# Scattering normed rows to expert regions inside the loop, with slot tiles loaded by register address

**Profile.** The page is one execution under the profiler, slowest core; times in us unless marked ns, Lnnn a source line. Parts: engine busy times, 40 slices in busy tenths (PEclk is TensorE's granted clock), DMA queues, the critical chain, the costliest instruction groups (busy, mean ns, idle before and its releaser), DMA issues. The chain is left out here.

```text
span 887.7 us, 17013 instructions
## 1 busy us (share of the span) xinstructions
PE 729.7 (82%) x4968; PEld 547.7 (62%) x4968; DVE 596.8 (67%) x1332; ACT 359.9 (41%) x686; POOL 408.9 (46%) x829
## 2 busy tenths in 40 slices
PE   2688899989797898898887522699999999948877
PEld 2576676656565666666555421567777777737767
DVE  4456877768666775686666434577777777747776
ACT  2125655545444454454456310233333333324443
POOL 2212433465556644664636686332223322227773
PEclk9757999969989887999785555699999999988999
DMA  4966767764556554654346600333333333348995
GB/s 124 139 87 102 120 120 125 125 108 82 104 104 108 92 100 97 108 96 81 67 153 252 260 12 1 101 119 131 126 126 128 134 129 127 120 160 258 309 295 176
DMA packets 83688, 115.54 MB, mean 130 GB/s; under 512 B 10113, under 2 KB 65969, under 8 KB 83473
## 3 DMA queue, kind: packets, MB, share of 16 engines
q1 hardware_dynamic: 75072, 88.37, 43.3%
q0 software_dynamic: 8528, 26.09, 9.8%
HBM read 57.76 MB, written 31.20 MB: 100 GB/s over the span
## 5 line engine op out<-in xcount | busy, mean ns | idle before, releaser
L841 DVE TENSOR_REDUCE neg_max<-scores 128x2 f32<-128x512 f32 x256 | 174.7, 687 | 124.1 <-PE scores L478 122.6
L558 ACT ACTIVATE probs<-scoresT 128x512 f32<-128x512 f32 x256 | 148.8, 597 | 176.5 <-PE scoresT L473 174.7
L1101 POOL DMA_INDIRECT rows<-token_rows,gather_idx x71 | 67.9, 956 | 151.6 <-PE xT_ps L1123 145.9
L473 PE MATMUL scoresT<-q_stack,k_stack 49*128 49x256 f32 x512 | 125.6, 349 | 9.4 <-DVE neg_max L841 3.5
L478 PE MATMUL scores<-k_stack,q_stack 48*128 48x256 f32 x512 | 126.6, 352 | 2.1 <-DVE neg_max L841 2.0
L473 PEld LDWEIGHTS scoresT<-q_stack,k_stack 49*128 49x128 f32 x512 | 82.5, 210 | 54.4 <-issue 28.2
L957 POOL TENSOR_TENSOR norm<-mv,eps 128x2 f32<-128x2 f32 x32 | 8.1, 254 | 179.3 <-DVE mv L641 169.1
L478 PEld LDWEIGHTS scores<-k_stack,q_stack 48*128 48x128 f32 x512 | 82.9, 211 | 4.4 <-DVE neg_max L841 3.3
L490 PE MATMUL quads_out<-probs,values 128*32 128x256 f32 x1024 | 83.1, 451 | 0.7 <-ACT probs L558 0.7
L989 POOL TENSOR_SCALAR token_hot<-consts,column_f 128x256 fp32r<-128x256 f32 x64 | 81.9, 1279 | 0.0
L1283 POOL DMA_INDIRECT pair<-hidden_rows,slot_idx x64 | 63.8, 997 | 38.9 <-DMA hidden_rows<-g 19.7
(11 more groups left out here) (178 smaller groups left out, 1773.8 us busy)
## 6 DMA issues: line engine op xcount, KB each, us to landing
hidden_rows<-g SPq DMA_DIRECT2D x71, 256.0 KB, 2.0
k_stack<-k_hi SPq DMA_DIRECT2D x64, 128.0 KB, 4.7
q_stack<-q_hi SPq DMA_DIRECT2D x64, 128.0 KB, 4.2
w_raw<-in_W1T SPq DMA_DIRECT2D x8, 1024.0 KB, 9.4
x_rows<-in_x SPq DMA_DIRECT2D x16, 256.0 KB, 5.3
ctxT<-in_ctxT SPq DMA_DIRECT2D x16, 256.0 KB, 5.3
k_stack<-k_lo SPq DMA_DIRECT2D x32, 128.0 KB, 4.6
q_stack<-q_lo SPq DMA_DIRECT2D x32, 128.0 KB, 5.2
```

The source lines that it names most:

```text
L473: return nc.tensor.matmul(st[:, h % 2, t * TOK:(t + 1) * TOK], stacked(ks, b, h, M_ROW + 1)[:, t * P:(t + 1) * P], stacked(qs, b, h, M_ROW ...
L558: nc.scalar.activation(probs[:, h % 8, :], st[:, h % 2, :], ACT.Exp).then_inc(s["exp_done"], 1)
L841: nc.vector.tensor_reduce(neg_max[:, :, col:col + 1], mx[:, h % 2, :].rearrange("p (t k) -> p t k", t=QT), AX.X, ALU.max, negate=True).the ...
L1101: nc.gpsimd.indirect_dma_start(out=rows[t % RING][:], out_offset=None, in_=io["rows"], in_offset=bass.IndirectOffsetOnAxis(ap=keep["gather ...
```

**Timings so far.**

| what | before |
|---|---|
| time, median of 3 runs | 887.23 us (880.45 to 894.64) |
| time of the profiled execution | 889.52 us |
| its span | 887.7 us |
| mean granted TensorE clock | 0.86 |
| PE busy | 729.7 us (82%) |
| DVE busy | 596.8 us (67%) |
| ACT busy | 359.9 us (41%) |
| POOL busy | 408.9 us (46%) |
| PE busy in 400 to 440 us | 34.89 us |
| PE busy in 500 to 560 us | 18.07 us (5.61 + 6.60 + 5.86) |
| PE busy in 640 to 700 us | 60.00 us |

**Reference program.**

```python
x = x + attention(_layernorm(x), ctx, ctx)          # q, k, v and output with biases bq, bk, bv, bo
y = _layernorm(x)
gate_scores = softmax(y @ Wg.T)                     # 8 experts
topk_val, topk_idx = top_k(gate_scores, 2); topk_val /= topk_val.sum() + 1e-9
for e in range(8):
    h = y @ W1[e].T + b1[e]                         # 256 -> 1024
    a, b = split(h, 2)
    out += ((a * sigmoid(b)) @ Wo.T + bo) * comb[..., e:e+1]
return x + out
```

**Modification.**

- v's bias is no longer added to v. Once, before the first batch, TensorE computes bv times Wo, and this is added to bo (`bo_all`). v is now copied by ScalarE at step 14; before, VectorE did it at step 15.
- `lists`, the one-hot tiles, their matmuls, the transposes and `gather_idx` are gone. GpSimd scatters the normed rows themselves, 128 at a time, by `dest_i` into the table `slot_rows` (regions are 128 rows longer); each of the 16 batches takes four scatters. The store of normed rows in token order is gone. `xn2` has five buffers.
- After routing, the sync engine reads each region's end from a tile into a register and stores 128 filler rows there.
- The expert block loads each slot tile with a plain DMA at an address from a register (`tile_row`), on the sync queue.
- GpSimd's two norms of an iteration share one chain for the reciprocal roots, stepped by a semaphore; before, each had its own, stepped by drains. The first norm's statistics move from step 14 to step 9.
- W1 has a new layout, hi beside lo for each expert, and its pieces are loaded and split at listed steps, from iteration 6 on; before, from iteration 16 on.

```diff
+    HIGH_AT = {(6, 5): (0, 0), (7, 5): (0, 1), (8, 5): (1, 0), (9, 5): (1, 1),
+               (15, 2): (2, 0), (15, 4): (2, 1), (15, 6): (3, 0), (15, 8): (3, 1), (15, 11): (4, 0), (15, 13): (4, 1),
+               (16, 14): (5, 0), (17, 0): (5, 1), (17, 1): (6, 0), (17, 7): (6, 1), (17, 8): (7, 0), (17, 9): (7, 1)}
+    LOW_AT = {(6, 7): (0, 0), (7, 7): (0, 1), (8, 7): (1, 0), (9, 7): (1, 1),
+              (15, 4): (2, 0), (15, 6): (2, 1), (15, 8): (3, 0), (15, 10): (3, 1), (16, 0): (4, 0), (16, 2): (4, 1),
+              (16, 15): (5, 0), (17, 4): (5, 1), (17, 5): (6, 0), (17, 7): (6, 1), (18, 3): (7, 0), (18, 4): (7, 1)}
...
         for i in ITERATIONS:
...
             if i == BATCH:
                 sp.wait_ge(s["scoresT_filled"], HEADS * (BATCH - 1))
-                load_w1(5, 6)
+                load_w1(5)
...
+            if i == W1_EARLY:
+                load_w1(0, 1)
...
-            if active(i - 3):
-                at_least(sp, s["xn2_done"], i - 3, 1, 1)
-                sp.dma_start(xn2_dram[i - 3], xn2[:]).then_inc(s["xn2_stored"], 16)
...
+            if i == BATCH - 2:
...
+                load_w1(2, 3)
             if i == BATCH - 1:
...
-                load_w1(0, 1, 2, 3, 4)
+                sp.wait_ge(s["scoresT_filled"], HEADS * (BATCH - 2))
+                load_w1(4)
...
+        sp.wait_ge(s["pad_row_set"], 1)
+        for e in range(EXPERTS):
+            row = sp.value_load(pad_row[0:1, e:e + 1], min_val=0, max_val=EXPERTS * REGION - P)
+            sp.dma_start(io["rows"][bass.ds(row, P), :], bo_all[:]).then_inc(s["padded"], 16)
         sp.wait_ge(s["x2_stored"], 16 * BATCH)
-        sp.wait_ge(s["xn2_stored"], 16 * BATCH)
+        sp.wait_ge(s["padded"], 16 * EXPERTS)
+        for p in range(2):
+            for half in range(2):
+                sp.wait_ge(placed[p][half], PLACE_DMAS * (BATCH // 4))
...
-                if step == 7 and pair_listed(i) is not None:
-                    list_tokens(i, *pair_listed(i))
...
+                if i == -LEAD and step == 14:
+                    pe.wait_ge(s["bv_wide_set"], KC)
+                    for c in range(KC):
+                        last = nc.tensor.matmul(misc[:, 2, 0:D], bv_wide[:, c, :], w_raw[:, WO, c, :],
+                                                start=(c == 0), stop=(c == KC - 1))
+                    last.then_inc(s["bo_moved"], 1)
...
-        turned = misc[:, RANK_BANK, 0:COLUMNS]
-        pe.wait_ge(s["lists_saved"], BATCH)
...
-        last.then_inc(s["slots_filled"], 1)
...
+                if step == 14 and active(i + LEAD):
+                    b = i + LEAD
+                    at_least(act, s["v_filled"], b, 1, 1)
+                    at_least(act, s["pv_filled"], b - VALUES, NQ, NQ)
+                    nc.scalar.activation(vals[b % VALUES][:, :, :, 0:HD],
+                                         bank("v").rearrange("p (t h e) -> p t h e", t=QT, e=HD),
+                                         ACT.Copy).then_inc(s["v_saved"], 1)
...
-                if step == 15 and active(i + LEAD):
-                    b = i + LEAD
-                    at_least(dve, s["v_filled"], b, 1, 1)
-                    at_least(dve, s["pv_filled"], b - VALUES, NQ, NQ)
-                    nc.vector.tensor_tensor(
-                        vals[b % VALUES][:, :, :, 0:HD],
-                        bank("v").rearrange("p (t h e) -> p t h e", t=QT, e=HD),
-                        bv_all[:].rearrange("p (h e) -> p h e", e=HD).unsqueeze(1).to_broadcast([P, QT, HEADS, HD]),
-                        ALU.add).then_inc(s["v_saved"], 1)
...
+        def place(p, half):
+
+            pool.wait_ge(s["dest_ready"], p + 1)
+            for k in range(2):
+                for t in range(QT):
+                    tile = QT * half + t
+                    nc.gpsimd.indirect_dma_start(
+                        out=io["rows"], in_=xn2[(2 * p + half) % NORMED][:, t, :], in_offset=None,
+                        out_offset=bass.IndirectOffsetOnAxis(ap=dest_i[p % 2][:, k, tile:tile + 1], axis=0)
+                    ).then_inc(placed[p % 2][half], 16)
+
+        norms(0, -1)
         for i in ITERATIONS:
-            if pair_listed(i) is not None:
-                mark_places(*pair_listed(i))
-            if active(i - 2):
...
-                normalise(x2, mv2, norm2, xn2, "xn2_done")
+            if pair_placed(i) is not None:
+                place(*pair_placed(i))
...
-            if active(i + LEAD + 1):
-                first_norm(i + LEAD + 1)
+            if active(i - 2) or active(i + LEAD + 1):
+                norms(i + LEAD + 1, i - 2)
...
     @block.sync
     def _(sp):
+        def fetch(t):
+            past(sp, s["xT_filled"], t - RING)
+            row = sp.value_load(keep["tile_row"][0:1, t:t + 1], min_val=0, max_val=EXPERTS * REGION - P)
+            sp.dma_start(rows[t % RING][:], io["rows"][bass.ds(row, P), :]).then_inc(gathered[t % RING], 16)
+
+        for t in range(RING - 1):
+            fetch(t)
...
         for t in TILES:
+            if t + RING - 1 < SLOT_TILES:
+                fetch(t + RING - 1)
             past(sp, s["g_done"], t)
             sp.dma_start(hidden_dram[t], g[t % HIDDEN_RING][:]).then_inc(stored[t % HIDDEN_RING], 16)
...
-    @block.gpsimd
-    def _(pool):
-        for t in TILES:
-            past(pool, s["xT_filled"], t - RING)
-            nc.gpsimd.indirect_dma_start(
-                out=rows[t % RING][:], out_offset=None, in_=io["rows"],
-                in_offset=bass.IndirectOffsetOnAxis(ap=keep["gather_idx"][:, t:t + 1], axis=0)
-            ).then_inc(gathered[t % RING], 16)
```

More of the change, by code:

```diff
@@ L29 @@
 HID = 512
-REGION = TOKENS
+REGION = TOKENS + P
 PAIR_TILES = 2 * QT
@@ L100, in attention_program @@
     k_lo = sb("k_lo", [P, KC, TOK], F32R)
-    bv_all = sb("bv_all", [P, D])
+    bv_wide = sb("bv_wide", [P, KC, P])
     ones = sb("ones", [BLOCKS, TOK])
+    w_raw = sb("w_raw", [P, 4, KC, D])
     qs, ks = [None] * RING, [None] * RING
-    for p in (1, 2, 0):
+    for p in (1, 2):
         qs[p] = sb(f"q_stack{p}", [P, BLOCKS, TOK], F32R)
         ks[p] = sb(f"k_stack{p}", [P, BLOCKS, TOK], F32R)
+    wqkv_hi = sb("wqkv_hi", [P, 3, KC, D], F32R)
+    wqkv_lo = sb("wqkv_lo", [P, 3, KC, D], F32R)
+    x_again = sb("x_again", [P, QT, D])
+    m_row = sb("m_row", [HALF, 2, TOK], F32R)
+    qs[0] = sb("q_stack0", [P, BLOCKS, TOK], F32R)
+    ks[0] = sb("k_stack0", [P, BLOCKS, TOK], F32R)
     probs = sb("probs", [P, 8, QT * TOK])
@@ L111, in attention_program @@
     vals = [sb(f"values{p}", [P, QT, HEADS, 2 * HD]) for p in range(VALUES)]
+    wo1_hi, wo1_lo = sb("wo1_hi", [P, KC, D], F32R), sb("wo1_lo", [P, KC, D], F32R)
+    w_hi = [wqkv_hi[:, n] for n in range(3)] + [wo1_hi[:]]
+    w_lo = [wqkv_lo[:, n] for n in range(3)] + [wo1_lo[:]]
+    bv = sb("bv", [P, KC])
+    x_res = sb("x_res", [P, QT, D])
+    x2 = sb("x2", [P, QT, D])
+    xn2T = sb("xn2T", [P, KC, TOK])
     wg = sb("wg", [P, KC, EXPERTS])
@@ L121, in attention_program @@
     attnT_lo = sb("attnT_lo", [P, KC, TOK], F32R)
-    xn2 = sb("xn2", [P, QT, D])
-    eps = sb("eps", [P, QT])
+    NORMED = 5
+    xn2 = [sb(f"xn2_{p}", [P, QT, D]) for p in range(NORMED)]
+    eps = sb("eps", [P, 2 * QT])
     stats1 = sb("stats1", [P, QT, 6])
     stats2 = sb("stats2", [P, QT, 6])
[L126 to L130, removed]
+    mv = sb("mv", [P, 2 * QT, 2])
+    mv2, mv1 = mv[:, 0:QT, :], mv[:, QT:2 * QT, :]
+    norm = sb("norm", [P, 4, 2 * QT])
+    w1, w1_in = keep["w1"], keep["w1_in"]
     consts, top, best, dest = (keep[n] for n in ("consts", "top", "best", "dest"))
@@ L142, in attention_program @@
     taken = sb("taken", [P, E])
[L143 to L151, removed]
+    dest_i = [sb(f"dest_i{p}", [P, 2, PAIR_TILES], I32) for p in range(2)]
+    pad_row = sb("pad_row", [P, E], I32)
     st = ctx.enter_context(nc.psum_tensor("scoresT", [P, 2, QT * TOK], F32))
@@ L165, in attention_program @@
         "attn_done attnT_lo_done x2_done ln1_stats ln2_stats gate_saved "
-        "xn_done x_res_done xn2_done "
+        "bv_wide_set bo_moved bo_done xn_done x_res_done xn2_done norm_step "
         "route_in later_set ones_bf_set regions_set route_step route_exp picks_ready ranked rank_saved "
-        "lists_clear coords_ready hots_ready hots_used lists_filled lists_saved lists_turned listsT_saved "
-        "chosen_set slots_filled tiles_step tile_expert_set").split()}
+        "dest_ready pad_row_set padded tiles_step tiles_set").split()}
     w1_hi_done, w1_lo_done = sem("a_w1_hi_done"), sem("a_w1_lo_done")
+    placed = [[sem(f"a_placed{half}_{p}") for half in range(2)] for p in range(2)]
+    PLACE_DMAS = 2 * QT * 16
     m_placed = [sem(f"a_m_placed{half}") for half in range(2)]
@@ L196, in attention_program @@
     RANK_BANK = 2
-    ROUTE_STEPS = 25
+    ROUTE_STEPS = 22
     def pair_begun(i):
@@ L298, in _ @@
                 stack(b, "k_stacked", k_hi, ks, 2)
-            if i == BATCH - 1:
[L300 to L304, removed]
```

(132 more changed lines are left out.)

118 lines of the change are left out of this document (48 added, 70 removed).

**After the run.** Change in run time: -6.1%.

The changed kernel took 832.71 us, the median of 4 runs (829.92 to 834.57), beside 889.45 us for the kernel before (now the median of 4 runs, 880.45 to 894.64). The ratio is 0.9391, with a 95% interval of 0.931 to 0.9473. The profiled execution has a span of 832.8 us against 887.7 us, 54.9 us less, and a mean granted TensorE clock of 0.895 against 0.86.

The account below looks back on a forecast made before the run. The prediction took TensorE to bound the attention loop and one chain to bound the tail. It subtracted 30 us for the loop and 17 us for the tail from 887 us, giving 840 us, range 818 to 864.

Parts of the forecast that it names:

- TensorE bounds the attention loop: Attention loop: TensorE sets the time, busy for 35 of every 40 us and waiting in order.
- TensorE waits 19.6 us for v's copy; about 24 us go.: Loop: 13 waits for VectorE's biased v copy, 19.6 us; copying on ScalarE one step earlier saves about 24 us over 16 batches.
- The list matmuls cost about 8 us in the loop beside their 11 us of wait.: Loop: deleting list matmuls, ten of sixteen halves there, saves about 8 us plus 11 us waiting for GpSimd's one-hot tiles.
- Of these 43 us I expect 30 to be kept.: Loop: of 43 us, 30 stay as gain, since VectorE's row maxima and the exponentials become the next limit.
- v term: Loop: about 24 us of TensorE's wait for the v copy go over 16 batches.
- list term: Loop: list matmuls cost about 8 us beside 11 us of wait for one-hot tiles.
- The tail, "17 us": Behind the loop: earlier cast of picks, scatters replacing one-hots and gather, and merged norm with freed projection give 17 us.
- forecast 4.7 and 4: Tail before dest_i: 4.7 us from picks no longer cast behind list matmuls, about 4 from merged norm and freed projection.
- forecast 8: Tail from dest_i to first expert transpose: 18 us replace 26.4 us of mostly one-hots and gather, so 8 us go.
- the risk named for the other side: Tail: eight register loads with pad stores on the sync queue, plus 1 KB-row scatters, add 25 us; slower had 0.03.
- the forecast had 4 and 4: Tail after the eight scatters: some 4 us for them to land and some 4 us for the first slot tile.
- The W1 pieces I count as nothing.: Loop: W1 pieces move between iterations but stay as many, counted as nothing; stalls from late loads belonged to the slower case.

**Why the prediction was right, and where its sum was wrong.**

The forecast was 840 us, from 818 to 864, faster with a chance of 0.88. The kernel took 832.71 us. Direction, size and range held. The picture of the loop did not, nor did two of the terms drawn from it; that their sum came out near was luck.

**The main cause.** The gain comes from taking the one-hot list matmuls out of TensorE's order at step 7. There they closed a ring through three engines: GpSimd's 21.4 us of work on end (two norms, the residual, four pairs of one-hot tiles), then TensorE's output projection, VectorE's residual sum and statistics, and GpSimd again after 7.65 us; 29.1 us for each iteration where 24.1 us were enough without lists. Moving those matmuls alone to step 14, all work kept, took the kernel from 890.75 to 843.44 us, 47 us. Six iterations then took 143.56 us, against 174.85 us before and 143.75 us in the changed kernel. This cause covers the whole gain in the loop: from the first batch's residual sum to the last one's the moved lists gained 42.5 us, the change 37.8 us. The other 18.5 us of the change lie behind the loop, and the moved lists have 1.0 us of them. The prediction began with "TensorE bounds the attention loop", since TensorE was busy 35 us of every 40. That was the step that failed: in the iterations with lists the ring set the period, and TensorE stood still in it.

**"TensorE waits 19.6 us for v's copy; about 24 us go."** Wrong. With v's copy put back on VectorE in the changed kernel it took 833.31 us against 830.40 us, 3 us that the intervals do not tell from nothing. Taking away one releaser gives only the distance to the next: between 80 and 440 us TensorE waited 7.5 us for v's copy, and 7.4 us for the copy of the head sums once v's was gone. In the kernel before, the wait in the iterations with lists fell beside GpSimd's 21.4 us of work: one of 1.63 us ended at 214.57 us, and the last one-hot tile, for which TensorE had to wait later anyway, was ready at 227.13 us. That it could give nothing there is read from the trace; with the lists moved the gain came although 13.5 us of this wait stayed.

**"The list matmuls cost about 8 us in the loop beside their 11 us of wait."** Mis-sized by more than half: 19 us forecast (8 and 11), 42.5 us measured between the same marks when only the place of these matmuls changed. The 8 us do not follow from the row either, which gives 24.7 us for all sixteen halves and so 15.4 us for ten. The error was in the step from wait to price. The waits of 1.2 to 1.4 us were added up as if each cost its own length. In one iteration 4.5 us passed on TensorE from the first list matmul to the projection (223.05 to 227.56 us), with only three more short matmuls in them, and VectorE had no row maximum to take for 7.02 us behind it. What the steady loop paid was 5 us for each iteration. The period with lists and that without could have been read from the marks of one operation for each iteration, and would have given the term.

**"Of these 43 us I expect 30 to be kept."** The stretch from the first batch's residual sum to the last one's gave 37.8 us. The factor stood in for what was not known, and no row gave it; a v term too large and a list term too small made up for each other.

**The tail, "17 us".** Right: 18.5 us (56.4 to 38.0) from the last residual sum to the first expert transpose, of which 11.2 us lie before the last `dest_i` (forecast 4.7 and 4) and 7.3 us behind it (forecast 8). The picks were ready at 486.12 us and cast at 486.42 us, so the 4.7 us behind the lists are gone. From dest_i to the first expert transpose the forecast had 18 us in place of 26.4, eight scatters, their landing and the first tile. The trace after shows 19.2 us (488.01 to 507.21):

```profile
488.01 0.36 DVE L771 CAST dest_i<-dest 128x8 int32<-128x8 f32 x1
...
488.70 1.00 POOL L970 DMA_INDIRECT slot_rows<-xn,dest_i  x1 [0.30 <-DVE dest_i L771]
...
489.41 8.63 SPq L338 DMA_DIRECT2D slot_rows<-bo_all  x8
...
497.88 0.96 POOL L970 DMA_INDIRECT slot_rows<-xn,dest_i  x1 [0.30 <-issue]
...
505.11 2.61 SPq L1068 DMA_DIRECT2D rows<-slot_rows  x3
...
507.21 0.69 PE L1098 MATMUL xT_ps<-ident,rows 128*128 128x128 f32 x2 [20.18 <-DMA rows<-slot_rows]
```

The scatters follow one another every 1.27 us and end at 498.84; the eight filler stores, which were the risk named for the other side, take 8.63 us beside them and end earlier. Another 6.3 us pass until the first tile is asked for, and 2.1 us until it is there; the forecast had 4 and 4. With only the lists moved to step 14, the stretch from dest_i to the first transpose took 30.6 us. What the changed kernel has over that one lies here and in the few us before. This was read from traces; the scatter was not run by itself.

**"The W1 pieces I count as nothing."** Nearly. The early loads of W1 stand ahead of the load of x_rows on the sync queue, VectorE waited 4.5 us for it, and that iteration was 29.7 us long among those of 23.3 us. With the loads put off to the ends of iterations 4 and 5, the kernel took 826.16 us against 830.40 us, with overlapping intervals, so the gain of about 4 us is not clear of the noise. The experts and the combine stayed as they were, as forecast: 325.8 and 325.6 us.

**The clock.** It rose from 0.86 to 0.895, which no term of the sum had. After TensorE had stood mostly idle between the list matmuls, the clock fell: in the kernel before it was granted at 1.00 until 227 us, then at 0.50, the lower of its two levels (1.2 GHz of 2.4), until about 230.6 us, although TensorE was at work again by then. Rows of 1 us each of the kernel before (span, PE busy, PEld, DVE, ACT, POOL busy, granted clock, DMA share, GB/s):

```profile
226.00:227.00 1.00, 0.00 (x0) 0.00 (x0) 0.00 (x0) 0.00 (x0) 1.00 (x1) 1.00 1.08 340
227.00:228.00 1.00, 0.82 (x4) 0.82 (x5) 0.00 (x0) 0.00 (x0) 0.13 (x1) 0.59 0.81 272
228.00:229.00 1.00, 1.00 (x6) 1.00 (x6) 0.00 (x0) 0.00 (x0) 0.00 (x0) 0.50 0.00 0
...
231.00:232.00 1.00, 1.00 (x10) 1.00 (x10) 1.00 (x2) 0.53 (x1) 0.00 (x0) 1.00 0.00 0
```

The Trainium skill says in "TensorE: Matmul & The Clock Gate", "Part 1: The HAM clock gate", that the throttled state is the default and that activity releases it; the trace agrees, since matmuls without use, put into the kernel before between the list matmuls, brought the granted clock in six iterations from 0.88 to 0.97. But they did not make the kernel faster (890.98 against 883.37 us): in the ring the faster clock shortened only the 7.65 us of TensorE and VectorE, to 6.16 us, and GpSimd's 21.4 us stayed.

**What to carry to other kernels.**

In a software pipeline of engines that each work in order, price an operation by the ring that it closes and not by the waits in front of it: follow one iteration from an engine back to itself, add up, and compare with the period. If the sum is the period, a step further down for the consumer may be worth as much as taking the work away; here one changed step number gave 47 us, and the six iterations took 143.56 us with the list work kept and 143.75 us without it. Before a wait is counted as gain, look for the releaser that comes second.

**What was not expected of the hardware.**

- The granted clock of TensorE and the time of the kernel came apart: with matmuls without use in TensorE's idle time it was granted at 0.97 instead of 0.88 over six iterations, which took 5.8 us less of 174.85, and the kernel as a whole was 1.1% slower (interval 0.1% to 2.2%).
- GpSimd's chains of tiny operations cost here by the step: one on 128x4 took 0.20 us, one on 128x2 0.19 us. Stepped by drains, the operations on 128x2 start every 0.34 us; stepped by a semaphore, those on 128x4 start every 0.28 us. So the reciprocal roots of two norms took 4.2 us in one chain (206.97 to 211.16 us) against 10.1 us in two (205.71 to 210.75 and 213.22 to 218.26 us). What this gave the kernel was not run by itself. The rows are of the kernel before and of the changed one:

```profile
207.83 0.19 POOL L964 TENSOR_TENSOR norm<-norm 128x2 f32<-128x2 f32 x1
208.17 0.19 POOL L961 TENSOR_TENSOR norm<-norm 128x2 f32<-128x2 f32 x1
```

```profile
208.70 0.20 POOL L939 TENSOR_TENSOR norm<-norm 128x4 f32<-128x4 f32 x1
208.98 0.20 POOL L936 TENSOR_TENSOR norm<-norm 128x4 f32<-128x4 f32 x1
```
